# A graph layer with softmax aggregation: source rows and edge attributes added by accumulating identity matmuls on TensorE

### What does this kernel compute?

```python
def reference(x, src, dst, edge_attr, W1, b1, g1, be1, W2, b2):   # N = E = 50000, C = 64, hidden 128, fp32
    msg = relu(x[src] + edge_attr) + 1e-7
    m = segment_max(msg, dst, N)                  # 0 where a node has no edge
    e = exp(msg - m[dst])
    alpha = e / segment_sum(e, dst, N)[dst]
    out = segment_sum(alpha * msg, dst, N) + x
    h = relu(layer_norm(out @ W1.T + b1, g1, be1))
    return layernorm(x + h @ W2.T + b2, axis=-1)
```

### What was edited?

TensorE now writes the transposed sum itself: for each of the four tiles of a step one matmul of the edge attributes with the identity, and a second of the gathered rows that accumulates on it. VectorE's sum is gone, and buffers are released by `turned` in its place. The same change also does the following:

- running states lie in one ring of four steps, so that the copies that carry a column on are made once in four steps;
- the snapshot of one column moves from VectorE to ScalarE;
- the mask of odd first edges is made ahead, spread by one more matmul (`pick[:, 2]`), and VectorE multiplies by it;
- the one-hot block over columns is one bf16 comparison of 128 x 1568 elements, laid out with the eight tiles innermost, and the edge's weight moves into the other one-hot block;
- nodes without edges gather a row of zeros, and the product that cleared them is dropped;
- several tiles share memory.

```diff
-    NO_ROW = 2 * 2 * HALF
+    ZERO_ROW = 2 * 2 * HALF
+    NO_ROW = ZERO_ROW + 2
+    MASKS = 6
...
-        col_ids = sb("col_ids", [P, NC], BF16)
+        col_ids = sb("col_ids", [P, NC, 2 * G], BF16)
...
-        e_sum = sb("e_sum", [P, RE, G, 2, C])
+        attr = sb("attr", [P, RE, G, 2, C])
         same_bc = sb("same_bc", [P, RE, GROUP])
-        state = sb("state", [P, 2, 3, GROUP + 1])
+        state = sb("state", [P, 3, RE * GROUP + 1])
...
+        def now(slot):
+
+            return slice(slot * GROUP + 1, slot * GROUP + GROUP + 1)
+
+        def late(slot):
+
+            return slice(slot * GROUP, slot * GROUP + GROUP)
+
+        def end_of(slot):
+
+            return slice((slot + RE - 1) % RE * GROUP + GROUP, (slot + RE - 1) % RE * GROUP + GROUP + 1)
...
-                wait(pool, e_summed, j - RE + 1)
+                wait(pool, turned, j - RE + 1)
...
+            then(v.tensor_tensor(step_rows[:, :, :], rawf[:, 1], rawf[:, 2], ALU.subtract), last=False)
+            then(v.tensor_scalar(odd_rows[:, :, :], raw[:, 1], 1, None, ALU.bitwise_and))
+            v.scalar_tensor_tensor(same_rows[:, 2], step_rows[:, :, :], 1.0, odd_rows[:, :, :],
+                                   ALU.is_equal, ALU.mult).then_inc(masks_made, 1)
...
-            then(v.tensor_scalar(minus_p[:, :, :], int_a[:, :, :], -1.0, None, ALU.mult))
+            then(v.tensor_scalar(minus_p[:, :, :], int_a[:, :, :], -1.0, 0.125, ALU.mult, ALU.add))
...
+            then(v.scalar_tensor_tensor(edge_w[:, :, :], int_a[:, :, :], 1.0, new_node[:, :, :], ALU.add, ALU.mult))
+            then(v.scalar_tensor_tensor(minus_p[:, :, :], edge_w[:, :, :], -0.0625, minus_p[:, :, :], ALU.mult, ALU.add))
...
+                v.scalar_tensor_tensor(upto[:, :, :], upto[:, :, :], 2.0, odd_has[:, :, :],
                                        ALU.mult, ALU.subtract).then_inc(mid_made, 1)
                 dve.wait_ge(mid_made, 2)
-                v.tensor_scalar(pair_row[:, :, :], upto[:, :, :], -1.0, 0.0, ALU.add, ALU.max).then_inc(p_dve, 1)
+                v.scalar_tensor_tensor(upto[:, :, :], upto[:, :, :], float(-1 - ZERO_ROW), some[:, :, :],
+                                       ALU.add, ALU.mult).then_inc(mid_made, 1)
+                dve.wait_ge(mid_made, 3)
+                v.tensor_scalar(pair_row[:, :, :], upto[:, :, :], float(ZERO_ROW), None, ALU.add).then_inc(p_dve, 1)
...
-                    wait(dve, carried, s.j)
-
-                    wait(dve, drop_made, s.j - 1)
-                    wait(dve, snapped, s.j - 1)
-                    v.tensor_tensor_scan(state[:, s.slot % 2, 0, 1:], same_bc[:, s.slot, :], msg_ps[:, s.slot % 2, :],
-                                         state[:, s.slot % 2, 0, 0:1], ALU.mult, ALU.max).then_inc(maxed, 1)
+
+                    wait(dve, drop_made, s.j - 2)
+                    wait(dve, snapped, s.j - RE + 1)
+                    v.tensor_tensor_scan(state[:, 0, now(s.slot)], same_bc[:, s.slot, :], msg_ps[:, s.slot % 2, :],
+                                         state[:, 0, 0:1] if s.known and s.j == 0 else state[:, 0, end_of(s.slot)],
+                                         ALU.mult, ALU.max).then_inc(maxed, 1)
...
-                if s and not (s.known and s.j == NI - 1):
+                if s and s.slot == RE - 1 and not (s.known and s.j == NI - 1):
 
                     dve.wait_ge(maxed, s.j + 1)
-                    wait(dve, drop_made, s.j)
-                    v.tensor_copy(state[:, 1 - s.slot % 2, 0, 0:1], state[:, s.slot % 2, 0, GROUP:GROUP + 1]).then_inc(carried, 1)
+                    v.tensor_copy(state[:, 0, 0:1], state[:, 0, RE * GROUP:]).then_inc(carried, 1)
...
+                    wait(dve, turned_back, q.j - RE + 1)
+                    v.tensor_tensor(quot[:, now(q.slot)], state[:, 2, now(q.slot)], log_d[:, q.slot % 2, :],
+                                    ALU.mult).then_inc(divided, 1)
+
+                    dve.wait_ge(partner_spread, q.j + 1)
+                    dve.wait_ge(divided, q.j + 1)
+                    if q.slot == 0:
+                        wait(dve, quot_carried, q.turn)
+                    v.tensor_tensor(back_ps[:, 0, :], back_ps[:, 0, :], quot[:, late(q.slot)], ALU.mult).then_inc(starts_made, 1)
+                    if q.slot == RE - 1 and not (q.known and q.j == NI - 1):
+                        v.tensor_copy(quot[:, 0:1], quot[:, RE * GROUP:]).then_inc(quot_carried, 1)
+                    first_hold = q.known and q.j == 0
                     wait(dve, turned_back, q.j - 1)
-                    v.tensor_tensor(quot[:, q.slot % 2, 1:], state[:, q.slot % 2, 2, 1:], log_d[:, q.slot % 2, :],
-                                    ALU.mult).then_inc(divided, 1)
-
-                    dve.wait_ge(divided, q.j + 1)
-                    wait(dve, quot_carried, q.j)
-                    wait(dve, rows_made, q.j)
-                    v.scalar_tensor_tensor(back_ps[:, 0, :], same_bc[:, q.slot, :], 0.0, quot[:, q.slot % 2, 0:GROUP],
-                                           ALU.is_equal, ALU.mult).then_inc(starts_made, 1)
-                    if not (q.known and q.j == NI - 1):
-                        v.tensor_copy(quot[:, 1 - q.slot % 2, 0:1], quot[:, q.slot % 2, GROUP:GROUP + 1]).then_inc(quot_carried, 1)
-                    first_hold = q.known and q.j == 0
                     dve.wait_ge(starts_made, q.j + 1)
                     if not first_hold:
                         dve.wait_ge(held, q.j)
                     v.tensor_tensor_scan(hold[:, q.slot % 2, :], same_bc[:, q.slot, :], back_ps[:, 0, :],
                                          0.0 if first_hold else hold[:, 1 - q.slot % 2, GROUP - 1:GROUP],
                                          ALU.mult, ALU.add).then_inc(held, 1)
-                if r:
-
-                    dve.wait_ge(a_made, r.j + 1)
-                    dve.wait_ge(d_made, r.j + 1)
-                    v.tensor_copy(snap[C:P, bass.ds(r.j, 1), :].rearrange("p a q -> p (a q)"),
-                                  state[C:P, r.slot % 2, :, bass.ds(column + 1, 1)].rearrange("p q a -> p (q a)")).then_inc(snapped, 1)
                 n = slot.step(1)
                 if n and n.known and n.j == NI - 1:
 
                     count_up_to()
                     find_block_starts()
-                if n:
-                    dve.wait_ge(gathered[n.slot], 128 * n.turn + 128)
-
-                    dve.wait_ge(attr_here[n.slot], 32 * n.turn + (48 if n.known and n.j == NI - 1 else 32))
-                    v.tensor_tensor(e_sum[:, n.slot], e_sum[:, n.slot], x_src[:, n.slot], ALU.add).then_inc(e_summed, 1)
                 h = slot.step(3)
                 if h:
 
                     wait(dve, counted, h.j - 1)
-                    for k in range(G):
-                        for half in range(2):
-                            ins = v.tensor_scalar(hot_c[:, h.slot % 2, 2 * k + half, :], col_ids[:, :],
-                                                  dst_c[:, bass.ds(h.j * G + k, 1), half],
-                                                  edge_w[:, bass.ds(h.j * G + k, 1), half], ALU.is_equal, ALU.mult)
-                    ins.then_inc(hot_c_made, 1)
-
-            dve.wait_ge(zero_set, 1)
-            pipeline(dve, edges, NI, RE, 3, 2)
+                    v.tensor_tensor(hot_c[:, h.slot % 2], col_ids[:, :, :],
+                                    dst_c[:, bass.ds(h.j * G, G), :].rearrange("p (a k) h -> p a (k h)", a=1).broadcast_to(
+                                        (P, NC, 2 * G)), ALU.is_equal).then_inc(hot_c_made, 1)
+
+            pipeline(dve, edges, NI, RE, 3, 2, back=2 + RE)
...
-                    v.tensor_tensor(agg[:, s.slot % 4], agg[:, s.slot % 4],
-                                    has[:, bass.ds(s.j, 1), :, :].rearrange("p b q (k a) -> p (b q k) a", a=1).broadcast_to(
-                                        (P, G, C)), ALU.mult).then_inc(agg_cut, 1)
-                    dve.wait_ge(agg_cut, s.j + 1)
...
                     pe.wait_ge(maxed, s.j + 1)
-                    wait(pe, carried, s.j)
+                    if s.slot == 0:
+                        wait(pe, carried, s.turn)
 
                     wait(pe, a_made, s.j - 1)
 
-                    t.matmul(drop_ps[:, s.slot % 2, :], ident[:, :], state[:, s.slot % 2, 0, 0:GROUP], start=True, stop=False,
+                    t.matmul(drop_ps[:, s.slot % 2, :], ident[:, :], state[:, 0, late(s.slot)], start=True, stop=False,
                              skip_group_check=True)
-                    t.matmul(drop_ps[:, s.slot % 2, :], minus_ident[:, :], state[:, s.slot % 2, 0, 1:], start=False, stop=False,
+                    t.matmul(drop_ps[:, s.slot % 2, :], minus_ident[:, :], state[:, 0, now(s.slot)], start=False, stop=False,
...
+                    wait(pe, rows_made, q.j)
+                    pe.sem_inc(back_open, 1)
+                    t.matmul(back_ps[:, 0, :], pick[:, 2, :], masks[:, bass.ds(q.j * GROUP, GROUP)],
```

(83 more changed lines are left out.)

68 lines of the change are left out of this document (35 added, 33 removed).

### Where does the old version spend its time?

One profiled execution on the slowest core, in us unless ns is written; L12 is line 12 of the kernel. 1 busy time (PEld: TensorE's weight loads), 2 busy tenths in 40 slices (PEclk: granted clock), 3 DMA queues, 4 the chain that ended last, 5 costly groups with the idle time before them and its releaser, 6 DMA issues.

```text
span 942.8 us, 15139 instructions
## 1 busy us (share of the span) xinstructions
PE 715.5 (76%) x2965; PEld 434.4 (46%) x2965; DVE 860.3 (91%) x1860; ACT 702.5 (75%) x1521; POOL 586.5 (62%) x601
## 2 busy tenths in 40 slices
PE   1466676677676677667775652999999999999996
PEld 1233343334332333334333321666666666666664
DVE  4899999999999999999999881899999999999997
ACT  0576776667676776767766520999999999999997
POOL 7777777777777777777777004755555555555540
PEclk9977767766768766866668755999999999999998
DMA  6234334433344444433443223333333333333331
GB/s 98 49 78 96 93 91 102 115 91 92 93 110 107 92 96 119 94 91 91 114 104 78 59 58 89 96 110 110 114 109 111 108 113 112 109 109 114 108 98 49
DMA packets 156760, 91.20 MB, mean 97 GB/s; under 512 B 70915, under 2 KB 147324, under 8 KB 156732
## 3 DMA queue, kind: packets, MB, share of 16 engines
q1 hardware_dynamic: 131464, 64.33, 24.1%
q0 software_dynamic: 18880, 25.73, 13.4%
q10 hardware_dynamic: 6392, 0.90, 0.7%
HBM read 52.21 MB, written 38.69 MB: 96 GB/s over the span
## 4 chain that ended last, share of the span: by engine, by line
DVE 29%; ACT 26%; issue 26%; PE 13%; DVEq 3%; DMA 2%; ACTq 1%; SPq 0%; POOL 0%; POOLq 0%
ACT sq L1058 6%; DVE state L704 6%; ACT h_n L1040 6%; ACT inv L1051 6%; DVE hot_c L754 5%; ACT z_sq L1045 3%; DVE hold L729 3%; DVE quot L715 3%; PE psum L891 3%; DVE below L698 3%; PE psum L884 3%; ACT o_t L1063 2%; PE psum L935 2%; PE psum L906 2%; DVE state L670 2%
## 5 line engine op out<-in xcount | busy, mean ns | idle before, releaser
L467 POOL DMA_INDIRECT x_src<-in_x_dram,src_idx x368 | 372.3, 1012 | 112.1 <-issue 111.5
L489 POOL DMA_INDIRECT agg<-seg_rows,pair_row x196 | 185.7, 947 | 156.7 <-DVE o_sum L802 111.5
L1024 ACT ACTIVATE off_p<-node_ids,minus_p 128x128 bf16<-128x128 bf16 x392 | 119.2, 389 | 23.8 <-DVE mid_cnt L574 23.8
L866 PE MATMUL psum<-state,ident 128*128 128x512 f32 x98 | 86.2, 977 | 55.4 <-DVE state L670 55.4
L935 PE MATMUL psum<-sq,mean_w 128*128 128x512 f32 x196 | 110.8, 647 | 10.8 <-ACT sq L1058 4.7
L927 PE MATMUL psum<-w_t,h_n 128*128 128x64 f32 x784 | 108.3, 281 | 1.7 <-ACT h_n L1040 1.7
L754 DVE TENSOR_SCALAR hot_c<-col_ids,dst_c,edge_w 128x196 bf16<-128x196 bf16 x392 | 106.1, 361 | 1.4 <-issue 1.4
L994 ACT ACTIVATE psum<-psum 128x512 f32<-128x512 f32 x49 | 28.5, 582 | 104.7 <-PE psum L870 104.7
L943 PE MATMUL psum<-o_t,w_t 128*128 128x256 f32 x392 | 101.6, 382 | 0.5 <-ACT o_t L1063 0.5
L927 PEld LDWEIGHTS psum<-w_t,h_n 128*128 128x128 f32 x784 | 94.9, 191 | 13.5 <-ACT h_n L1040 1.9
L1015 ACT ACTIVATE row_out<-psum,eps_col 128x1024 f32<-128x1024 f32 x49 | 54.6, 1114 | 61.8 <-PE psum L884 61.8
(11 more groups left out here) (167 smaller groups left out, 1464.2 us busy)
## 6 DMA issues: line engine op xcount, KB each, us to landing
seg_rows<-row_out SPq DMA_DIRECT2D x98, 256.0 KB, 2.9
x_src<-in_x_dram SPq DMA_DIRECT2D x97, 128.0 KB, 2.1
out_dram<-row_out SPq DMA_DIRECT2D x97, 128.0 KB, 1.8
e_sum<-in_edge_attr_dram SPq DMA_DIRECT2D x91, 128.0 KB, 2.5
x_src<-in_x_dram,src_idx POOLq DMA_INDIRECT x368, 2.5
agg<-seg_rows,pair_row POOLq DMA_INDIRECT x196, 2.5
e_sum<-in_edge_attr_dram ACTq DMA_DIRECT2D x6, 128.0 KB, 4.7
x_src<-in_x_dram,src_slot POOLq DMA_INDIRECT x24, 4.0
```

The lines of the kernel that those rows point to most:

```text
L467: nc.gpsimd.indirect_dma_start(out=x_src[:, slot, k, half, :], out_offset=None, in_=x, in_offset=bass.IndirectOffsetOnAxis(ap=which, axis= ...
L489: nc.gpsimd.indirect_dma_start(out=agg[:, j % 4, 2 * q:2 * q + 2, :].rearrange("p k c -> p (k c)"), out_offset=None, in_=seg_rows[0:NO_ROW ...
L1024: ins = a.activation(off_p[:, 2 * k + half, :], node_ids[:, :], ACT.Abs, bias=minus_p[:, bass.ds(h.j * G + k, 1), half])
```

### How long did it take before?

| stretch of the profiled execution (us) | TensorE busy | VectorE busy | ScalarE busy | GpSimd busy | granted TensorE clock |
|---|---|---|---|---|---|
| 0 to 25, preparation | 3.5 | 12.3 | 1.3 | 18.0 | 1.00 |
| 25 to 525, edge stage | 349.3 | 484.3 | 345.9 | 381.0 | 0.72 |
| 525 to 575, end of the edges, merge | 22.4 | 34.1 | 14.3 | 1.8 | 0.60 |
| 575 to 943, node stage | 340.3 | 329.6 | 341.0 | 185.7 | 0.97 |

### Faster or slower?

The edit cost 21.2% of the run time.

The changed kernel takes 1145.3 us (1140.6 to 1147.1, four runs) beside 944.8 us for the kernel before: 1.212 times the time, 95% interval 1.207 to 1.216. It is slower, as forecast, but by some 200 us where 31 were forecast, and it lies far above the range.

The account below looks back on a forecast made before the run. It took TensorE's work between the hold scan and the next max scan to bound the edge step: +0.8 us a step, times 49 about +39 us. With -8 us in the node stage, 944 + 39 - 8 = 975 us, range 932 to 1010.

Parts of the forecast that it names:

- The path: Edge stage: TensorE finishes hold transposes and counting matmuls first, so messages come about 4.1 us after the hold scan, not 2.76.
- The lead before the passes: Edge stage, hold scan's end to TensorE's first message matmul: 1.23 us before, shortened by 0.25 us a step.
- The length of the passes: Edge stage, TensorE: eight fp32 identity matmuls, sixteen passes at an estimated 0.18 us each, 2.9 us a step.
- The savings on VectorE: Edge stage: carries made only every fourth step and the cheaper multiply save 0.3 us a step.
- The node stage: Node stage, ScalarE busy 341 of 368 us: dropping the VectorE product (40.7 us) gives perhaps -8 us.
- The rival that was named: Edge stage: passes take 0.13 us and start 0.5 us earlier, only savings remain, about 921 us; chance of faster 0.25.

### Why the forecast had the right sign and far too small a size

**The main cause.** In each step VectorE ends with the hold scan, which carries the result of a finished node on, and its next step starts with the max scan, which needs the messages that TensorE writes at the end of its program. What TensorE does between the two scans is on the path. The change made that longer: eight fp32 matmuls with the identity, sixteen recorded passes, stand where four transposes stood, and the eight counting matmuls before them now read with a step of 16 bytes. In one step of the trace TensorE worked 7.3 us after the hold scan, with VectorE idle for 6.5 us of it, and the next max scan came 7.38 us after the hold scan's end, where it had come after 2.76 us. The same work, with only the identity matmuls moved ahead of the transposes that wait for the quotient and the hold scan, took 921.7 us instead of 1145.3, 2.5% less than the kernel before. So the loss comes from the length of the work at this place, not from its sum. The move raised the granted clock too (0.89 beside 0.69 between 60 and 500 us), and no run separates the two.

**The path, right.** The forecast was that messages would be ready too late behind the hold scan, since TensorE would still finish transposes and counting first. The trace shows that: the max scan waits 302.4 us for the last identity matmul, beside 10.2 us for the transposes before.

**The lead before the passes, wrong, and the largest step that failed.** The forecast took over the 1.23 us from the hold scan's end to the first message matmul, and shortened it by 0.25 for a better clock. It was 3.75 us in that step of the trace, and 3.63 in the mean of the steps between 100 and 500 us. About half of the error is one cost that was put at nothing. The new layout of the one-hot block has the eight tiles innermost, so that a counting matmul reads its 196 columns 16 bytes apart. Eight of them took 2.96 us, against 1.51 us at half rate and 0.84 us at full rate with adjacent columns. The forecast spoke of this block only as less work for VectorE (which fell from 2.18 to 0.95 us) and did not cost what reads it. With eight comparisons of adjacent columns put back the lead was 2.27 us and the kernel took 1078.4 us: 67 us of the loss. The time with the stride is the same at both clock levels (2.96 us at 0.50, 2.93 us at 1.00), so the clock does not set it there. The Trainium skill, page "Advanced Engine Details and Errata", section "SBUF Cachelines", says that the on-chip memory wants at least two accesses to a 16-byte line for full speed and that each access to another line is penalised; a step of 16 bytes is that case, and the trace agrees, with 2.96 us against 1.51.

The other half is the clock. The 1.23 us came from a single step whose stretch ran at a granted clock of 1.00, so that no better one was to be had; over the steps between 100 and 500 us the kernel before had 1.79 us in the mean, and 2.27 us in steps where TensorE ran at half rate, the same as the 2.27 us above.

**The length of the passes, too small.** Sixteen passes were forecast at 0.18 us each, 2.9 us, from matmuls of the node stage, where the granted clock is 0.97. In that step they took 3.59 us, 0.22 each, at a granted clock of 0.50, the 1.2 GHz level (3.45 us in the mean of the steps between 100 and 500 us). Where they ran ahead of the transposes, the clock was 1.00 and they took 1.89 us. So 2.9 us fits neither clock: it is half as long again as the 1.89 us at the clock that it was read at, and too short for the one that came. That the two errors partly cancel is luck. Why the clock fell is not shown. With the sum put back on VectorE, and the strided reads left, the kernel took 1052.6 us: 93 us of the loss. With both undone it took 958.2 us, 187 us less, so that the two add up to 160 us and 27 us go only when both are gone.

**The savings on VectorE, absent.** The forecast gave 0.3 us a step to carries made every fourth step and to a cheaper multiply. From the start of the max scan to the end of the hold scan a step takes 7.64 us in the mean between 100 and 500 us, 7.54 before. In one step of each trace the copies that went had stood in gaps between instructions that depend on each other.

**The node stage, wrong.** 8 us were forecast for the dropped product of 40.7 us on VectorE. From the first sum (at 783.8 us, before at 582.7) to the end the stage takes 361.5 us, 360.1 before. ScalarE is busy 341 of 368 us there in both kernels, and taking work from VectorE gave nothing back.

**The rival that was named, right in kind, its number met by luck.** It said that shorter passes that start earlier could hide, with about 921 us. With the passes moved ahead the kernel took 921.7 us, but by another sum: the condition is their place, which the forecast had not seen as a choice, and the gain comes from the shorter step, 9.98 us beside 10.48, and not from 8 us of the node stage.

**What stays open.** 12.5 us remain over the kernel before when both terms are undone (1.2%); the step is 10.79 us there. The granted clock between 60 and 500 us is 0.70 in both kernels, so its mean does not carry it. Which other part does, the matmul that spreads the mask, the snapshot on ScalarE or the ring of states, was not tried.

### What carries over to other kernels?

When work moves to another engine, read from that engine's timeline what it has to finish first, and who waits for it: the same matmuls gave a kernel of 1145.3 us behind the hold scan and one of 921.7 us ahead of it. When a tile gets a new layout for the engine that writes it, price the engines that read it as well. Take a duration from several steps and not from one, and from a stretch with the same granted clock as the one that it will stand in.

### What did the runs show of the hardware?

- Eight bf16 matmuls with 196 moving columns each, 16 bytes apart, take 2.96 us at a granted clock of 0.50 and 2.93 us at 1.00, 1.9 ns a column. With adjacent columns they take 1.51 and 0.84 us.
- A VectorE comparison of 128 x 1568 bf16 elements took 0.95 us with an adjacent write and 7.06 us with a write step of 392 bytes.
- A gather on GpSimd that starts during such a comparison is held for as long: it took 7.07 us in place of 0.94, and ended 0.32 us after the comparison. The Trainium skill, page "SBUF — State Buffer", section "Who interferes with whom", says that a VectorE instruction with two inputs in SBUF contends with a GpSimd instruction that reads SBUF; the trace agrees, with those two numbers, if the gather counts as one for its indices in SBUF, which no run here shows by itself.
- Less work can go with a lower clock: with the passes taken away and the strided reads left, TensorE's granted clock in the edge stage (60 to 500 us) was 0.56, in one run, beside 0.69 with them and 0.89 with them moved ahead, where TensorE is busy 419.8 of the 440 us. What sets the clock is not shown.
